# Rows of the experts in units of 64, and the rank products one shared step later

## What was changed

The rows of an expert are now padded to a multiple of 64. Its whole tiles of 128 rows come first, and what is left of each expert, 64 rows or none, goes to small tiles behind all whole ones: 31 tiles of 128 rows and 9 of 64, in 40 bodies. A whole tile beyond what is needed takes two units of 64. The place of a row is computed with the number of whole tiles and of small ones up to its expert, and rows beyond their expert's whole tiles are shifted. In the small tiles of the loop TensorE's waits are instructions of their own. The rank products come behind step 3 of the shared network instead of step 2, and VectorE's split of step 5 stands before it waits for them; the payloads of the scattered rows are spread accordingly.

```diff
-TILES = N * TOPK // TR + E - 1
+FULL = N * TOPK // TR - 1
+TN = TR // 2
+SLOTS = N * TOPK // TN + E - 1
+TILES = FULL + SLOTS - 2 * FULL
+XS_TILES = (SLOTS + 1) // 2
...
-ROWS_AT = (6, 7, 8, 10, 11, 12, 13, 14, 15, 16, 18, 19, 20, 21)
+ROWS_AT = (7, 8, 9, 10, 11, 12, 13, 14, 15, 16, 17, 18, 19, 20, 21)
...
-HALVES_AT = (4, 5, 6, 7, 7, 9, 10, 11, 12, 13, 14, 15, 17, 18, 19, 20)
+HALVES_AT = (4, 5, 7, 8, 9, 10, 11, 12, 13, 14, 15, 16, 17, 18, 19, 20)
...
-RANKS_AT = 2
+RANKS_AT = 3
...
-LATE_TILES = (N * TOPK - N) // TR
+LATE_TILES = (N * TOPK - N - (E - 1) * TN) // TR
...
         def tiles(eng, body, late=None):
 
             for j in range(4):
-                body(j, j % 2, 2)
+                body(j, j % 2, 2, TR, TR)
             with eng.Fori(2, LATE_TILES // 2) as i:
-                body(2 * i, 0, 2)
-                body(2 * i + 1, 1, 2)
+                body(2 * i, 0, 2, TR, TR)
+                body(2 * i + 1, 1, 2, TR, TR)
             if late:
                 late()
-            with eng.Fori(LATE_TILES // 2, TILES // 2 - 1) as i:
-                body(2 * i, 0, 2)
-                body(2 * i + 1, 1, 2)
-            for j in range(TILES - 3, TILES):
-                body(j, j % 2, min(2, TILES - 1 - j))
+            with eng.Fori(LATE_TILES // 2, FULL // 2) as i:
+                body(2 * i, 0, 2, TR, TR)
+                body(2 * i + 1, 1, 2, TR, TR)
+            body(FULL - 1, 0, 2, TR, TR)
+            body(FULL, 1, 2, TR, TN)
+            with eng.Fori(FULL // 2 + 1, TILES // 2 - 1) as i:
+                body(2 * i, 0, 2, TN, TN)
+                body(2 * i + 1, 1, 2, TN, TN)
+            body(TILES - 2, 0, 2, TN, TN)
+            body(TILES - 1, 1, 0, TN, TN)
...
-            def load_tile(j, par):
+            def load_tile(j, par, n):
                 if not first(j, 2):
 
                     wait_alone(sp, "sp", up_ps, UPS * (j - 1))
-                sp.dma_start_transpose(xsT[par].rearrange("p (g t) -> p g t", t=TR),
-                                       half_rows[bass.ds(j * TR, TR), 2 * R_X:2 * (R_X + D)]).then_inc(xs_in[par], 16)
-
-            load_tile(0, 0)
-            load_tile(1, 1)
-
-            sp.dma_start(meta[:], xs_dram.rearrange("(j p) d -> p j d", p=P)[:, :, 0:4]).then_inc(meta_in, 16)
+                at = j * TR if n == TR else j * TN + FULL * TN
+                sp.dma_start_transpose(xsT[par][:, 0:2 * DC * n].rearrange("p (g t) -> p g t", t=n),
+                                       half_rows[bass.ds(at, n), 2 * R_X:2 * (R_X + D)]).then_inc(xs_in[par], 16)
+
+            load_tile(0, 0, TR)
+            load_tile(1, 1, TR)
...
-            def add_tile(j, par):
+            def add_tile(j, par, n):
 
                 wait_alone(pool, "pool", y_ready, j + 1)
-                for t in range(TH):
-                    if t == 0 and not first(j):
-                        for k in range(TH):
-                            wait_alone(pool, "pool", added[k], 16 * j)
-                    nc.gpsimd.indirect_dma_start(
-                        out, bass.IndirectOffsetOnAxis(idu[:, par, t:t + 1], axis=0),
-                        ysb[par][t], None, compute_op=ALU.add).then_inc(added[t], 16)
-
-            add_tile(0, 0)
-            add_tile(1, 1)
-            with pool.Fori(1, TILES // 2) as i:
-                add_tile(2 * i, 0)
-                add_tile(2 * i + 1, 1)
-            add_tile(TILES - 1, 0)
+                if not first(j):
+                    wait_alone(pool, "pool", added[0], 16 * j)
+                nc.gpsimd.indirect_dma_start(
+                    out, bass.IndirectOffsetOnAxis(idu[0:n, par, 0:1], axis=0),
+                    ysb[par][0][0:n], None, compute_op=ALU.add).then_inc(added[0], 16)
...
-            counted, base, ends = te
+            split_shared(POOL_SPLITS[-1] + 1)
             dve.wait_ge(rank_ps, 1)
-            link(nc.vector.tensor_scalar(te_i[:], bank[4][:, B * E:(B + 1) * E], float(TR - 1), None, ALU.add))
-            link(nc.vector.tensor_single_scalar(te_i[:], te_i[:], TR.bit_length() - 1, op=ALU.arith_shift_right))
-            link(nc.vector.tensor_copy(counted[:], te_i[:]))
-            link(nc.vector.tensor_tensor(shares, upto, counted[:].rearrange("p (o f) -> p o f", o=1).to_broadcast([P, E, E]), ALU.mult))
+            link(nc.vector.tensor_scalar(units_i[:], bank[4][:, B * E:(B + 1) * E], float(TN - 1), None, ALU.add))
+            link(nc.vector.tensor_single_scalar(units_i[:], units_i[:], TN.bit_length() - 1, op=ALU.arith_shift_right))
+            nc.vector.tensor_copy(units[:], units_i[:])
+            link(nc.vector.tensor_single_scalar(whole_i[:], units_i[:], 1, op=ALU.arith_shift_right))
+            link(nc.vector.tensor_copy(counted[:, 0], whole_i[:]))
+            link(nc.vector.scalar_tensor_tensor(counted[:, 1], counted[:, 0], -2.0, units[:], ALU.mult, ALU.add))
+            for k in range(2):
+                ins = nc.vector.tensor_tensor(shares[:, k], upto, counted[:, k:k + 1, :].to_broadcast([P, E, E]), ALU.mult)
+            link(ins)
             link(nc.vector.tensor_reduce(ends[:], shares, AX.X, ALU.add))
+            nc.vector.tensor_scalar(halves_at[:], ends[:, 0, E - 1:E], 2.0, 2.0 * FULL, ALU.mult, ALU.max)
+            nc.vector.tensor_scalar(bound[:], ends[:, 0], float(TR), None, ALU.mult)
+            nc.vector.tensor_scalar(limits[:, 0], ends[:, 0], 2.0, None, ALU.mult)
             link(nc.vector.tensor_tensor(base[:], ends[:], counted[:], ALU.subtract))
-            nc.vector.scalar_tensor_tensor(offs, base[:].rearrange("p (o e) -> p o e", o=1).to_broadcast([P, B, E]), float(TR),
+            nc.vector.tensor_scalar(limits[:, 1], ends[:, 1], halves_at[:, 0:1], None, ALU.add)
+            link(nc.vector.tensor_scalar(shift[:], base[:, 1], halves_at[:, 0:1], float(TN), ALU.add, ALU.mult))
+            nc.vector.tensor_tensor(shift[:], shift[:], bound[:], ALU.subtract)
+            nc.vector.scalar_tensor_tensor(offs, base[:, 0:1, :].to_broadcast([P, B, E]), float(TR),
                                            bank[4][:, 0:B * E].rearrange("p (b e) -> p b e", e=E),
                                            ALU.mult, ALU.add).then_inc(ranks_read, 1)
+            link(nc.vector.tensor_tensor(above, offs, bound[:].rearrange("p (o e) -> p o e", o=1).to_broadcast([P, B, E]), ALU.is_ge))
+            link(nc.vector.tensor_tensor(above, above, shift[:].rearrange("p (o e) -> p o e", o=1).to_broadcast([P, B, E]), ALU.mult))
+            link(nc.vector.tensor_tensor(offs, offs, above, ALU.add))
...
-            split_shared(POOL_SPLITS[-1] + 1)
+            split_shared(POOL_SPLITS[-1] + 2)
...
-            def split_tile(j, par):
+            def split_tile(j, par, n):
                 for q in range(UPS):
                     dve.wait_ge(g_ready, UPS * j + q + 1)
                     if q == 0 and not first(j, 2):
                         dve.wait_ge(down_ps, j - 1)
-                    hi = hs[par][:, UC * q * TR:UC * (q + 1) * TR]
-                    lo = hs[par][:, (HC + UC * q) * TR:(HC + UC * (q + 1)) * TR]
-                    nc.vector.tensor_copy(hi, hbuf[:, q, :]).then_inc(h_hi, 1)
+                    hi = hs[par][:, UC * q * n:UC * (q + 1) * n]
+                    lo = hs[par][:, (HC + UC * q) * n:(HC + UC * (q + 1)) * n]
+                    nc.vector.tensor_copy(hi, hbuf[:, q, 0:UC * n]).then_inc(h_hi, 1)
                     dve.wait_ge(h_hi, UPS * j + q + 1)
-                    nc.vector.tensor_tensor(lo, hbuf[:, q, :], hi, ALU.subtract).then_inc(h_ready, 1)
-
-            def weigh(j, par):
+                    nc.vector.tensor_tensor(lo, hbuf[:, q, 0:UC * n], hi, ALU.subtract).then_inc(h_ready, 1)
...
+                m = meta[:, bass.ds(j, 1), :]
+                y = ysb[par][0][0:n]
+                nc.vector.tensor_tensor(y, bank[4 + par][0:n, 0:D], b2f[0:n, bass.ds(e * D, D)], ALU.add).then_inc(biased_y, 1)
+                nc.vector.tensor_copy(idu[0:n, par, :], m[0:n, :, 3])
                 wait_alone(dve, "dve", biased_y, j + 1)
-                for t in range(TH):
-                    ins = nc.vector.tensor_scalar(ysb[par][t], ysb[par][t], m[:, t, 0:1], None, ALU.mult)
-                ins.then_inc(y_ready, 1)
-
-            def body(j, par, more):
+                nc.vector.tensor_scalar(y, y, m[0:n, 0, 0:1], None, ALU.mult).then_inc(y_ready, 1)
...
+            def wait_tile(w, j, s, value):
+
+                if w == TN and not isinstance(j, int):
+                    wait_alone(pe, "pe", s, value)
+                else:
+                    pe.wait_ge(s, value)
+
+            def up_part(j, par, base, q, w):
                 for h in range(UC):
                     up_addresses(base, UC * q + h)
                 if q == 0:
-                    pe.wait_ge(xs_in[par], 16 * (j // 2) + 16 if isinstance(j, int) else 8 * (j - par) + 16)
+                    wait_tile(w, j, xs_in[par], 16 * (j // 2) + 16 if isinstance(j, int) else 8 * (j - par) + 16)
                 if not first(j, 2):
```

(125 more changed lines are left out.)

21 lines of the change are left out of this document (10 added, 11 removed).

## The program it belongs to

```python
logits = xf @ gate_w + gate_b                      # xf: 2048 x 256
top_w, top_i = jax.lax.top_k(logits, K)            # K = 2
gw = jax.nn.softmax(top_w, axis=-1)
combine = (gw[:, :, None] * one_hot(top_i, E)).sum(axis=1)
out = zeros_like(xf)
for e in range(E):                                 # E = 8
    h = gelu(xf @ w1[e] + b1[e])                   # 256 -> 1024
    out = out + combine[:, e:e + 1] * (h @ w2[e] + b2[e])   # 1024 -> 256
shared = gelu(xf @ ws1 + bs1) @ ws2 + bs2
return out + shared
```

## Baseline

| | |
|---|---|
| time, median of three runs | 480.01 us (478.36 to 482.02) |
| profiled execution, its own time | 477.76 us |
| span of the profiled execution | 476.0 us |
| granted TensorE clock, mean | 0.992 |
| PE busy | 456.9 us, 96% |
| DVE busy | 357.4 us, 75% |
| ACT busy | 311.4 us, 65% |
| POOL busy | 245.8 us, 52% |
| PE busy, 180 to 200 us | 16.44 of 20 us, clock 0.91 |
| PE busy, 200 to 260 us | 60.0 of 60 us |
| PE busy, 260 to 460 us | 199.7 of 200 us |
| PE busy, 460 to 476 us | 8.02 of 16 us |

### Profiler output for the unedited kernel

One profiled execution on the slowest core, in us unless ns is written; L12 is line 12 of the kernel. 1 busy time (PEld: TensorE's weight loads), 2 busy tenths in 40 slices (PEclk: granted clock), 3 DMA queues, 4 the chain that ended last, 5 costly groups with the idle time before them and its releaser, 6 DMA issues.

```text
span 476.0 us, 17116 instructions
## 1 busy us (share of the span) xinstructions
PE 456.9 (96%) x6326; PEld 388.5 (82%) x6327; DVE 357.4 (75%) x837; ACT 311.4 (65%) x852; POOL 245.8 (52%) x282
## 2 busy tenths in 40 slices
PE   7999999999999997999999999999999999999993
PEld 3566688898999864666668999999999999999992
DVE  4798788899999977987975886666656666666562
ACT  4997799999999986877864754443344334433440
POOL 4889999999755636477840023332223223322232
PEclk9999999999999999999999999999999999999998
DMA  8704447746765297135347444333253322233222
GB/s 307 276 9 95 95 130 197 226 141 205 213 192 156 96 309 266 40 137 186 125 131 177 115 99 56 44 45 64 47 45 44 61 49 44 44 60 50 44 34 35
DMA packets 61539, 55.81 MB, mean 117 GB/s; under 512 B 37808, under 2 KB 52016, under 8 KB 61360
## 3 DMA queue, kind: packets, MB, share of 16 engines
q1 hardware_dynamic: 54336, 45.66, 34.0%
q0 software_dynamic: 7152, 9.44, 11.2%
HBM read 30.94 MB, written 19.03 MB: 105 GB/s over the span
## 4 chain that ended last, share of the span: by engine, by line
PE 77%; POOL 11%; DVE 5%; DMA 4%; issue 2%; ACT 2%; SPq 0%; POOLq 0%; DVEq 0%; ACTq 0%
PE banks L1301 37%; PE bank L1301 34%; PE bank L1408 5%; DMA out<-xrow,idu 2%; POOL W L620 2%; DMA W<-wproj 1%; POOL W L606 1%; POOL W L598 1%; POOL W L596 1%; POOL W L597 1%; POOL W L612 1%; ACT W L785 1%; POOL W L605 1%; PE bank L1458 1%; PE bank L1432 1%
## 5 line engine op out<-in xcount | busy, mean ns | idle before, releaser
L907 ACT ACTIVATE hbuf<-banks,b1t 128x128 f32<-128x128 f32 x312 | 88.8, 368 | 113.7 <-PE banks L1301 111.3
L698 POOL DMA_INDIRECT out<-xrow,idu x39 | 61.4, 1575 | 167.2 <-DVE xrow L1274 129.0
L1301 PE MATMUL banks<-xrow,W 128*128 128x128 bf16 x1872 | 110.9, 219 | 0.3 <-issue 0.3
L1301 PEld LDWEIGHTS banks<-xrow,W 128*128 x1872 | 107.3, 98 | 1.8 <-issue 0.6
L1301 PE MATMUL bank<-W,xT 128*128 x936 | 108.4, 273 | 0.0
L1301 PEld LDWEIGHTS bank<-W,xT 128*128 128x128 bf16 x936 | 90.0, 98 | 9.7
L761 ACT ACTIVATE W<-banks,mx 128x128 f32<-128x128 f32 x256 | 70.0, 408 | 2.0 <-DVE mx L977 2.0
L1255 DVE TENSOR_TENSOR xT<-hbuf,xT 128x512 bf16<-128x512 f32 x78 | 54.0, 693 | 2.7
L1253 DVE CAST xT<-hbuf 128x512 bf16<-128x512 f32 x78 | 36.2, 464 | 20.7 <-ACT hbuf L907 19.9
L684 POOL DMA_INDIRECT xs_dram<-W,place x32 | 39.6, 1237 | 18.3 <-DVE W L1188 10.1
L982 DVE TENSOR_TENSOR W<-bank,W 128x512 bf16<-128x512 f32 x64 | 43.9, 688 | 6.4 <-ACT W L767 4.8
(11 more groups left out here) (172 smaller groups left out, 721.7 us busy)
## 6 DMA issues: line engine op xcount, KB each, us to landing
stage<-wts SPq DMA_DIRECT2D x26, 512.0 KB, 4.1
xs_dram<-hbuf SPq DMA_DIRECT2D x13, 396.0 KB, 4.9
W<-wts SPq DMA_DIRECT2D x10, 512.0 KB, 7.7
W<-d_dram SPq DMA_DIRECT2D x32, 128.0 KB, 3.6
W<-ctxT SPq DMA_DIRECT2D x4, 512.0 KB, 6.0
xrow<-x SPq DMA_DIRECT2D x4, 512.0 KB, 8.2
d_dram<-W SPq DMA_DIRECT2D x16, 128.0 KB, 3.7
out<-xrow SPq DMA_DIRECT2D x4, 512.0 KB, 3.4
```

The costliest lines, as they stand in the source:

```text
L698: nc.gpsimd.indirect_dma_start(out, bass.IndirectOffsetOnAxis(idu[:, par, t:t + 1], axis=0), ysb[par][t], None, compute_op=ALU.add).then_i ...
L907: ins = nc.scalar.activation(hbuf[:, q, c * TR:(c + 1) * TR], bank[UPS * par + q][:, c * TR:(c + 1) * TR], ACT.Gelu, bias=b1t[:, par, UC * ...
L1301: return nc.tensor.matmul(o, a, b, start=start, stop=stop, **kw)
```

## Forecast, written ahead of the run

The prediction took TensorE, busy all the time from about 261 us on, to set the pace. Gains of 4.6 (tiles), 1.5 (tail) and 2.5 (ranks) sum to 8.6 us: 480.0 becomes 471.4 us, range 466 to 477.

## On the chip

Run time went down by 1.0%.

The changed kernel took 474.58 us, median of seven runs (472.47 to 477.54); the kernel before took 479.17 us in the seven runs beside it (477.36 to 482.02). The ratio is 0.9898, with a 95% interval from 0.9868 to 0.9928: faster by 1.0%, 4.6 us, where 8.6 us were forecast. The profiled executions have spans of 472.3 us and 476.0 us.

What follows compares the result with a forecast made beforehand.

Steps and rivals of the forecast that it cites:

- the side: Whole kernel: faster by over 1% at 0.79, within 1% at 0.15, slower by over 1% at 0.06.
- The main cause: Tile stage on TensorE: eight whole tiles (42.4 us) out, nine small ones (37.8 us) in, 4.6 us gained.
- A small tile's price: Small tile on TensorE: up products 1.4 to 1.9 us, down products still 2.62, taken as 4.2 us.
- The rival that a small tile would be held at 5.3 us: Tile stage: 5.3 us or more per small tile, kernel 485 us; slower by over 1% was given 0.06.
- The failed term: Shared stage: ranks one step later gain up to 4 us, less the longer routing chain, 2.5 us net.
- The first half: Selection wait of 3.56 us on TensorE: mostly filled by a 2.6 us shared step, possibly keeping the clock up.
- The step of the prediction that failed: Shared stage: filled wait gains up to 4 us; a dozen small VectorE operations in the routing chain cost about 2.
- The second failed term: Tail behind TensorE's last product: scatter-adds with half the rows take 3.5 us instead of 4.38, saving about 1.5 us.
- the largest term: Tile stage: small tiles in place of whole ones, 4.6 us gained.
- the other two terms: Tail behind TensorE's last product, 1.5 us, and rank move in the shared stage, 2.5 us net.

Runs made afterwards that it cites:

- the same base: The kernel before with a plain DMA of the same bytes loading each tile's rows instead of the transposing one: 478.79 us, ratio 1.000.

## Review

### Why the prediction was right on the side and the tiles, and too large by four microseconds

**The main cause, forecast rightly.** The gain comes from the tile stage: eight tiles of 128 rows at 5.30 us are replaced by nine of 64 rows at 4.25 us in the mean, 42.4 us by 38.2. The stage from the first tile's up products to TensorE's last product fell from 207.42 to 203.17 us, 4.25 us; forecast were 4.6, from an estimate of 4.2 us per small tile. With the small tiles alone and the rank products left in their old place the stage took 203.1 us just the same, and the kernel 475.41 us against 478.79: 3.4 of the 4.9 us that the full change brings over the same base.

**A small tile's price.** The forecast took 30 to 39 ns for an up product of 64 columns from a row of the attention, and left the down products at 2.62 us, because they stream 256 columns however many rows the tile has. Measured: from the start of the 48 up products to the down products behind them 1.40 us where those have 128-row weights, 29 ns each, against 56 ns at 128 columns, and 1.50 us where they have 64-row weights. The Trainium skill, TensorE: Matmul & The Clock Gate, section Back-to-back issue gap, gives, as the gap of an isolated product, about 60 cycles for up to 64 columns, 134 for 128 and 262 for 256. At 2.4 GHz that is 25, 56 and 109 ns, and the trace agrees at 128 and 256 (2.68 us / 48, 2.62 us / 24); at 64 it is 4 ns above. The same section gives about 81 ns for 128 columns in a stream of weight loads and products, and this trace, which is such a stream, does not agree: 56 ns.

Halving the rows thus saved 1.05 us of 5.30, a fifth and not a half. The rival that a small tile would be held at 5.3 us by instruction issue and register arithmetic did not come about. Its own 0.24 us over 4.0 did not go when the loop was written out and the separate wait instructions fell away (4.24 us again). It is seen from the first down products with 64-row weights on; the one small tile that was followed by down products of a whole tile took 4.02. It stands at the changes between the two kinds: from up to down products 1.50 us in place of 1.40, from down to up 2.7 to 2.9 in place of 2.62. The last 48 down products, two tiles' in one row without a change, took 5.43 us with 64-row weights against 5.40 with 128. Why a change costs more is open.

**The failed term: 2.5 us for the ranks.** The forecast let a shared step fill the 3.56 us wait for the selection, counted up to 4 us with the clock, took 2 us off for a longer routing chain and had 2.5 left. The first half held: the wait fell to 0.97 us, and the clock, whose mean was 0.72 in the 6 us behind the long wait (0.52 over 7 us in another run), stayed at 1.00. With the rank move alone, on whole tiles and the short chain, the kernel took 476.36 us against 478.79, 2.4 us less, and the shared stage 78.5 us against 80.1 and 81.3. Yet that is nearly all clock. For the rank products and the shared step behind them TensorE needed 5.20 us in the kernel before and 6.42 in another execution, 3.73 with the move: 1.5 and 2.7 us that the low clock had cost. The 2.6 us of waiting that the move saved came back for the most part as waiting for ScalarE. The move put a wait of 0.24 us for it on TensorE, and then one of 1.7: TensorE now comes to an up product whose buffer ScalarE has still to read, while ScalarE loads a table for the exponential and another to return (1.28 us each). And the longer chain takes 1.4 us more, 79.8 us against 78.5: the places of the rows are ready 3.9 us later (195.60 against 191.71 in the kernel before), 2.3 of them by the added operations (5.2 us in place of 2.9), the rest because the split of step 5, put ahead, waits for ScalarE first. So the first payload is late, ScalarE stands 2.6 us for its rows (1.3 with the short chain), the gelus behind it are late, and TensorE waits another 1.0 us. The net of move and chain is 0.3 us in one profiled pair and 1.5 us in another, according to how long the clock had stayed low before. The step of the prediction that failed is the one that took the filled wait as gained and priced the long chain by its own length only: it left out ScalarE, which TensorE meets behind the moved products and which stands behind VectorE's chain.

**The second failed term: 1.5 us off the tail.** The forecast gave an add of 64 rows 3.5 us from start to start, just under a small tile, and took 1.5 us off the tail for it, where its own figures (4.38 less 3.5) give 0.9. An add of 64 rows took 3.8 to 4.1 us as a rule, where the last one of 128 rows took 4.38, but 4.4 and 4.7 us once each, and 5.85 and 5.66. The tiles come every 4.24 us or a little more, so a late landing is made good only over several tiles. The chain is behind before the first small add, since the adds of the last two whole tiles took 4.58 and 5.44 us while the tiles already came every 4.0 to 4.3, and it reaches the end behind: in the changed kernel every add from 429.55 us on waited for the one before it (in two other kernels with small tiles and one chain all but two did), and the tail grew from 7.98 to 8.71 us in place of shrinking. In another pair it shrank by 0.8 us, from 7.96 to 7.15, and over four profiled executions with small tiles and one chain it was 6.7 to 8.7 us: half a microsecond less in the mean, not 1.5. With the adds in two independent chains, so that each waits only for the last but one, the kernel took 470.75 us against 473.85, 3.1 us less, with TensorE's last product at the same 465.55 us: the waiting of the adds for each other set the end, not TensorE alone. The last add waits in any case: the last two tiles' results come 2.6 us apart, closer than even the 3.5 us of the forecast. The Trainium skill, DMA: Bandwidth & Descriptors, section Anatomy of one DMA - SWDGE (gpsimd) path, gives such a DMA a fixed part of about 2.0 us and one that goes with the bytes; the trace agrees in so far as half the bytes saved only about 0.4 us of 4.38, but from start to start, GpSimd's own 1.4 to 1.6 us included, an add takes about twice that fixed part.

**The sum.** By stretches of the first profiled pair: 4.25 for the tiles (4.6 forecast), 0.3 for the shared stage (2.5), -0.7 for the tail (1.5), and -0.1 before it: 3.7 us; by medians 4.6. The time of 474.58 us lies in the range of 466 to 477, towards its upper end, by the side and the largest term; the other two terms, 4.0 of the 8.6 us, brought -0.4 us in this pair and 2.3 in the other.

### What to carry to other kernels

When padding is cut by smaller tiles, price a small tile from the operands that shrink: what streams along the other dimension stays whole, and here half the rows cost four fifths of a tile. Then compare its new period with every serial helper, above all a chain of dependent DMAs, for here a DMA of half the bytes was only 0.4 us shorter, and what was hidden by one tile at 5.3 us sets the end at 4.2. A gap filled in one engine's queue pays only as far as the next engine in order (here ScalarE, with its table loads and payloads) can give the next operand sooner as well.

### What the runs showed of the hardware that was not expected

- The same scatter-add of 64 rows in the same place took 3.8 to 4.1 us from start to start in most cases and 5.85 us once (5.66 us in another run). Why is open; VectorE then waited 2.2 us for its landing and did not cause it.
- The clock behind an identical wait of 3.6 us was 0.72 over 6 us in one execution and 0.52 over 7 us in another. For the rank products and the step behind them that is 5.20 or 6.42 us, and it alone makes the shared stage 80.1 or 81.3 us, a spread as large as the effects that were looked for in it.
- Two kinds of products alternate at a cost: with 64-row weights in the down products a tile takes 4.24 us or more, while the first one, between down products with 128-row weights, took 4.02 us, though the columns streamed are the same. Forty-eight down products in one row cost the same with either (5.43 and 5.40 us).
